# Dense attention: softmax sums from the same stationary tile as the values, sorted afterwards by 0/1 matmuls

## Chip, cores and metric

One core of one Trainium2 chip runs the whole program. The metric is the device time of one execution in microseconds (us).

## What is computed

Two transformer-like layers on x of (8, 256, 256). The change is in layer 0's attention, with 16 heads of 16 columns and a key mask:

```python
qh, kh, vh = proj(q, Wq, bq), proj(k, Wk, bk), proj(v, Wv, bv)   # (B, H, N, dk)
score = jnp.einsum('bhnd,bhmd->bhnm', qh, kh)
score = jnp.where(mask, jnp.float32(-1000000000.0), score)
attn = jax.nn.softmax(score, axis=-1)
x = jnp.einsum('bhnm,bhmd->bhnd', attn, vh)
return x.transpose(0, 2, 1, 3).reshape(B, N, D) @ Wo.T + bo
```

Here q is the normalised x and k, v come from a context of the same shape. Behind it follow a mixture of experts, a block-sparse attention (layer 1) and a second mixture; these stages keep their code.

## The kernel before

The program is five phases, one behind the other: `setup`, `attention` (dense), `mixture`, `attention` (sparse), `mixture`. Each phase has one program per engine, and every engine runs its program in order; semaphores (`wait_ge`, `then_inc`) tie them together. The dense attention has one step for each of the 8 batch items, i = 0 to 7. The steps are software pipelined: step i exponentiates and weighs item i, finds the score maxima of item i + 1, projects and splits the queries and keys of item i + 2, and finishes item i - 1. Within a step all engines count heads n = 0 to 15, and what each does at which head is written out by hand: `QUERIES` is at head 1, `KEYS` at 4, `VALUES` at 6, `MAXIMA` at 10, `OUTPUTS` (the weighted sums of four heads each, called rounds) at 7, 12, 15 and, for round 3, at head `LAST_OUTPUTS` = 3 of the next step, the output projection `PROJECT` at 8.

TensorE: `scores_q` (L1027) makes two score matmuls for each head of item i + 1 and adds the mask floor through an identity matmul (L1036, L1039); VectorE's `maximum` (L797, line L801) reduces them, and a score of head k waits until the maximum of head k - 2 is taken. `scores_k` (L1050, line L1059) makes the transposed scores of item i, ScalarE exponentiates them into one of eight buffers `pt` (L719), GpSimd multiplies the bits by 0 or 1 (`mask`, L471, line L477), and `outputs` (L1063) weighs the values. `queries` and `keys` (through `project`, L1004, line L1007) and `values` (L1019) are fp32 matmuls; each fp32 matmul shows as two instructions in the trace.

`outputs(b, p, r)` works on four heads at once, one for each 32-row strip of the result: its stationary tiles have 32 columns and sit side by side in the array. A pair of rounds shares one tile of PSUM: the stationary tile `vz` holds a head's 16 value columns at 0 to 15 or at 16 to 31 (even or odd round) and zeros beside them, so that both rounds add up into the same 256 columns. A second set of matmuls (`den` = 1) does the same with `den_ones`, ones instead of values, into the other 256 columns. VectorE's `normalise` (L813) takes the reciprocal of the sums and multiplies (L819, L823), once for each tile, that is twice an item: tile 0 at head 13 of the item's step, tile 1 at head 4 of the next step.

The queries and keys are split into three bf16 parts. ScalarE rounds (`high`, `middle`, L575 and L579), VectorE subtracts (`q_rest`, `k_rest`, L337; `q_low`, `k_low`, L343), SP stores the parts to DRAM and brings them back stacked (`store_parts`, `stack`, L358 to L377) for the scores of the next step. On ScalarE, head 4 holds in this order: the exponential, the issue of the expert weights' load, `k_high` (bias, L568, and rounding), and the second rounding of the queries. On VectorE, head 4 holds three maxima, the divide of tile 1, `q_rest` and `q_low`; head 5 `k_rest`; head 6 two maxima; head 7 `k_low`.

The array `c.wT[1]` (layer 1's turned weights) is written in the mixture that follows; until then nothing uses it.

Of the kernel before, what the change touches and what calls it, by code (L numbers as in the profile page):

```python
# [26 lines left out]
P = 128  # L27
# [77 lines left out]
def setup(nc, c, ins):  # L105
    F = c.first
    T0 = 2 * QT
    with ExitStack() as st:
# [76 lines left out]
        @block.vector  # L185
        def _(dve):
            nc.vector.memset(c.ones[:, :], 1.0).then_inc(s["ones"], 1)


            for n, block_, u, value in ((0, 0, 0, 1), (0, 1, 0, 1), (0, 0, 1, 0), (0, 1, 1, 0),  # L190
                                        (1, 0, 0, 0), (1, 1, 0, 0), (1, 0, 1, 1), (1, 1, 1, 1),
                                        (2, 0, 0, 1), (2, 1, 0, 0), (2, 0, 1, 0), (2, 1, 1, 1)):
                nc.vector.memset(c.den_ones[block_ * BLOCK:(block_ + 1) * BLOCK, n, u * DK:(u + 1) * DK], float(value))

            dve.wait_ge(F["mask"], 16)
            nc.vector.tensor_reduce(c.every[:, 0:T0], c.mask8[:, 0:T0, :], AX.X, ALU.min).then_inc(s["every"], 1)
            dve.wait_ge(s["every"], 1)
            nc.vector.tensor_scalar(c.keep[:, 0:T0], c.every[:, 0:T0], -1.0, 1.0, ALU.mult, ALU.add).then_inc(s["keep"], 1)
            nc.vector.tensor_scalar(c.depth[:, 0:T0], c.every[:, 0:T0], NEG, -NEG, ALU.mult, ALU.add).then_inc(s["keep"], 1)

            dve.wait_ge(F["x"], 16)
            for t in range(T0):
                nc.vector.bn_stats(c.stat[:, t, :], c.x[:, t, :]).then_inc(s["stat"], 1)
            dve.wait_ge(s["stat"], T0)
            for t in range(T0):
                nc.vector.bn_aggr(c.mv[:, t, :], c.stat[:, t, :]).then_inc(s["var"], 1)
            dve.wait_ge(s["var"], T0)
            v = c.mv[:, 0:T0, 1]
            nc.vector.tensor_scalar(v, v, LN_EPS, None, ALU.add).then_inc(s["eps"], 1)
            dve.wait_ge(s["root"], 1)  # L210
            inverse_root(nc, dve, s["rstd"], 0, c.rstd0[:, 0:T0], c.newton0[:, 0:T0], v)

            dve.wait_ge(s["cst"], 3)
            nc.vector.tensor_scalar(row[:, :], row[:, :], 4, 1, ALU.logical_shift_right, ALU.bitwise_and).then_inc(s["odd"], 1)
            dve.wait_ge(s["odd"], 1)
            nc.vector.tensor_copy(c.odd[:, :], row[:, :]).then_inc(s["odd"], 1)
# [22 lines left out]
def attention(nc, c, ins, layer):  # L239
# [9 lines left out]
    with ExitStack() as st:  # L249
# [32 lines left out]
        else:  # L282
            rec = sb("rec", [P, S], F32)
            counts = [sb(f"counts{p}", [P, KT * S], I32) for p in range(2)]
            fall = mp[32:33, 0, :]
            names += " counts every keep keepdiag floor item_ps item unseen_out bo_step bo_out"
            bo_part = c.bo_part
# [21 lines left out]
        OUTPUTS, LAST_OUTPUTS = ((7, 10, 15), 2) if sparse else ((7, 12, 15), 3)  # L309
        COUNT = 1  # L310
        REST, LOW = (4, 5), (4, 7)
        PROJECT = (12, 13) if sparse else (8, 8)
# [150 lines left out]
        def _(pool):  # L463
# [40 lines left out]
            for p in range(2):  # L504
                nc.gpsimd.memset(vz[p][:, :, :, :], 0.0).then_inc(s["cst"], 1)
            if sparse:
                nc.gpsimd.memset(m[:, :, :], 0.0).then_inc(s["mzero"], 1)
            if not sparse:
                pool.wait_ge(s["q_parts"], 1)
                pool.wait_ge(s["keep"], 2)  # L510
# [30 lines left out]
        def _(act):  # L541
# [58 lines left out]
            def round_out(b, r):  # L600

                act.wait_ge(s["o_ps"], ROUNDS * b + r + 1)
                if later(b) or r >= 2:
                    act.wait_ge(s["o"], ROUNDS * b + r - 1)
                nc.scalar.copy(sums[r % 2][:, :], ps_o[:, 1, :]).then_inc(s["o_out"], 1)
                nc.scalar.copy(out[r % 2][:, :], ps_o[:, 0, :]).then_inc(s["o_out"], 1)  # L606

            def load_weights(i):
# [105 lines left out]
            for i, p, has_max, has_prep in steps(act):  # L714
                for n in range(H):
# [27 lines left out]
                    if n == VALUES and has_max and sparse:  # L743
                        v_out(i + 1, 1 - p)
                    if n == LAST_OUTPUTS and later(i) and sparse:
                        round_out(i - 1, ROUNDS - 1)
# [4 lines left out]
            if sparse:  # L751
                round_out(B - 1, ROUNDS - 1)


        @block.vector
        def _(dve):
# [17 lines left out]
            def v_out(b, p):  # L774
# [4 lines left out]
                for t in range(KT):  # L779
                    for odd in range(2):  # L780
                        op = nc.vector.tensor_tensor(vz[p][:, t, odd:H:2, odd * DK:(odd + 1) * DK], v[:, t, odd:H:2, :],
                                                     c.bv[:, :].rearrange("p (h d) -> p h d", d=DK)[:, odd:H:2, :], ALU.add)
                    op.then_inc(s["v"], 1)

# [28 lines left out]
            def normalise(b, r, p):  # L813

                done = OUTS * b + r
                dve.wait_ge(s["o_ps"], ROUNDS * b + 2 * r + 2)
                if later(b) or r:
# [119 lines left out]
            for i, p, has_max, has_prep in steps(dve):  # L937
# [4 lines left out]
                for n in range(H):  # L942
# [5 lines left out]
                    if sparse:  # L948
                        if n >= 8:
                            invert(i, n // 4 - 2, n % 4)  # L950
                        elif later(i):
                            invert(i - 1, n // 4 + 2, n % 4)
                    elif n == LAST_OUTPUTS + 1 and later(i):
                        normalise(i - 1, OUTS - 1, 1 - p)
# [10 lines left out]
                    if n == VALUES + 1 and has_max and not sparse:  # L965
                        v_out(i + 1, 1 - p)
                    if n == OUTPUTS[1] + 1 and not sparse:
                        normalise(i, 0, p)
# [11 lines left out]
        def _(pe):  # L980
# [82 lines left out]
            def outputs(b, p, r):  # L1063
# [8 lines left out]
                if not sparse and not odd and later(b):  # L1072
                    pe.wait_ge(s["o"], OUTS * b + tile - 1)
                for den in range(2):
                    for t in range(KT):
                        for g in range(4):
# [4 lines left out]
                            else:  # L1081
                                out = ps_o[rows, tile, den * S:(den + 1) * S]

                                start, stop = t == 0 and not den and not odd, t == KT - 1 and bool(odd)
                            lhs = c.den_ones[:, 2 if sparse else odd, :] if den else vz[p][:, t, head(4 * r + g), :]
                            op = nc.tensor.matmul(out, lhs, rhs, start=start, stop=stop, tile_position=(0, 32 * g),  # L1086
                                                  skip_group_check=not sparse)
                op.then_inc(s["o_ps"], 1)

            def project_out(b, p, t, qf_count):  # L1090
# [110 lines left out]
            for i, p, has_max, has_prep in steps(pe):  # L1201
                prepared = i + 3 if has_prep else B
                for n in range(H):
# [16 lines left out]
                    if n in OUTPUTS:  # L1220
                        outputs(i, p, OUTPUTS.index(n))
                    for t in range(QT):
                        if n == PROJECT[t] and later(i):
                            project_out(i - 1, 1 - p, t, prepared)
                    if n == VALUES and has_max:
                        values(i + 1, 1 - p, prepared)
            outputs(B - 1, 1, ROUNDS - 1)

            pe.wait_ge(s["y"], B - 1)
# [687 lines left out]
def program(nc, ins, out):  # L1917
# [4 lines left out]
    with ExitStack() as st:  # L1922
# [12 lines left out]
        c.before, c.ones = sb("before", [P, P], BF16), sb("ones", [P, P], BF16)  # L1935
        c.den_ones = sb("den_ones", [P, 3, 2 * DK])
        c.odd = sb("odd", [P, 1])
# [56 lines left out]
```

## Time and profile before

| | |
|---|---|
| median of 3 runs | 1026.71 us (1021.74 to 1027.05) |
| profiled execution, its own time | 1022.73 us |
| its span | 1021.0 us |
| busy: TensorE matmuls, weight loads | 831.7 us, 628.1 us |
| busy: VectorE, ScalarE, GpSimd | 645.3, 457.2, 424.6 us |
| mean granted TensorE clock | 0.896 of 2.4 GHz |
| dense attention's steps | about 76 to 322 us of the span |

Times in the profile are us from the span's start. Line numbers (L1086) are those of the kernel before. PE is TensorE, PEld its weight loads, DVE VectorE, ACT ScalarE, POOL GpSimd, SP the DMA-issuing SyncE. In the order of time, a row has start, length, engine, line, operation, result and operands, shape, count, and in brackets how long the engine had stood idle and what ended it. Rows of one kind close together are merged into one.

### The profile page before, as it was taken

How to read it: one execution, taken by the hardware profiler on the slowest of the kernel's cores; microseconds unless marked ns; L12 is line 12 of the kernel's file. 1: busy time of each engine (PE TensorE's matmuls, PEld its weight loads, DVE VectorE, ACT ScalarE, POOL GpSimd, SP SyncE). 2: the span in 40 equal slices, each digit the busy share in tenths (PEclk: the TensorE clock that was granted, in tenths of full speed). 3: DMA queues.
4: the chain of work that ended last, by engine and by line, in shares of the span. 5: the costliest groups of instructions: out<-in, count | busy, mean ns of one | idle time of the engine just before them, and what ended most of it. 6: DMA issues, size and time to landing. Idle time of an engine off the chain costs nothing. (4 is left out here: it accounts for less than half of the span.)

```text
span 1021.0 us, 19967 instructions
## 1 busy us (share of the span) xinstructions
PE 831.7 (81%) x6406; PEld 628.1 (62%) x6407; DVE 645.3 (63%) x1350; ACT 457.2 (45%) x763; POOL 424.6 (42%) x412
## 2 busy tenths in 40 slices
PE   5448999999984869999955899999885639999954
PEld 4326656566542859999832566666553639999941
DVE  5456688887733632222258799999976756656657
ACT  4254434444341344444241666666562225555522
POOL 2104676656783022222121355556453015555522
PEclk9678999999997579999975999999997559999987
DMA  6604445445412201111066555554311202222235
GB/s 170 136 23 124 106 105 143 110 126 116 120 43 69 97 27 42 32 41 32 22 119 170 134 137 131 139 142 137 100 45 53 83 22 68 70 70 72 70 113 169
DMA packets 127715, 95.10 MB, mean 93 GB/s; under 512 B 15994, under 2 KB 120607, under 8 KB 127520
## 3 DMA queue, kind: packets, MB, share of 16 engines
q1 hardware_dynamic: 104976, 58.75, 23.3%
q10 hardware_dynamic: 17104, 20.25, 6.0%
q0 software_dynamic: 5568, 15.25, 5.0%
q8 instruction: 37, 0.61, 0.3%
q14 instruction: 30, 0.25, 0.1%
HBM read 66.88 MB, written 26.50 MB: 91 GB/s over the span
## 5 line engine op out<-in xcount | busy, mean ns | idle before, releaser
L719 ACT ACTIVATE a_pt<-ps 128x512 f32<-128x512 f32 x256 | 144.9, 598 | 162.5 <-PE ps L1059 146.0
L477 POOL TENSOR_TENSOR a_pt<-a_pt,a_counts 128x512 int32<-128x512 int32 x128 | 163.8, 1303 | 120.7 <-ACT a_pt L719 120.0
L801 DVE TENSOR_REDUCE a_m<-ps 128x2 f32<-128x512 f32 (+1 forms) x256 | 164.6, 680 | 53.7 <-PE ps L1039 35.7
L1036 PE MATMUL ps<-a_ks,a_qs 96*128 96x256 bf16 x512 | 115.1, 294 | 46.2 <-DVE a_m L801 21.8
L1839 PE MATMUL ps<-f_xsT,f_w 128*128 128x128 f32 x1232 | 150.8, 279 | 0.0
L1839 PEld LDWEIGHTS ps<-f_xsT,f_w 128*128 128x128 f32 x1232 | 146.2, 196 | 0.1
L1869 PE MATMUL ps<-w,f_hT 128*128 x616 | 142.8, 380 | 2.1 <-DVE f_y L1676 1.3
L1869 PEld LDWEIGHTS ps<-w,f_hT 128*128 128x128 f32 x616 | 112.6, 190 | 15.8 <-issue 2.9
L1649 DVE TENSOR_TENSOR f_hT<-ps,f_b 128x512 f32<-128x512 f32 (+1 forms) x58 | 50.2, 866 | 111.0 <-PE ps L1839 109.9
L830 DVE RECIPROCAL a_sums<-a_sums 128x128 f32<-128x128 f32 x128 | 112.8, 919 | 6.4 <-ACT a_out L606 6.4
L1059 PE MATMUL ps<-a_qs,a_ks 99*128 99x256 bf16 (+1 forms) x512 | 94.9, 277 | 18.3 <-ACT a_pt L719 11.0
L1036 PEld LDWEIGHTS ps<-a_ks,a_qs 96*128 96x128 bf16 x512 | 47.1, 101 | 94.5 <-DVE a_m L801 49.6
L1423 POOL DMA_INDIRECT f_xs<-normed,f_source x58 | 59.3, 1023 | 106.9 <-DVE f_source L1642 83.9
L1487 ACT COPY f_w<-w 128x1024 f32 (+1 forms) x58 | 76.6, 1325 | 26.7 <-issue 16.6
L1498 ACT ACTIVATE f_hT<-f_hT 128x512 f32<-128x512 f32 (+1 forms) x58 | 44.7, 770 | 88.8 <-DVE f_hT L1649 88.8
L1059 PEld LDWEIGHTS ps<-a_qs,a_ks 99*128 99x128 bf16 (+1 forms) x512 | 44.5, 99 | 52.6 <-ACT a_pt L719 22.8
L1086 PE MATMUL ps<-a_pt,a_vz 128*32 128x256 f32 x1024 | 70.9, 396 | 5.3 <-POOL a_pt L477 4.0
L1086 PE MATMUL ps<-a_pt,den_ones 128*32 128x256 f32 x1024 | 69.5, 390 | 0.0
L1039 PE MATMUL ps<-floor,identb 128*128 128x256 bf16 (+1 forms) x256 | 67.2, 291 | 0.0
L1438 POOL DMA_INDIRECT results<-f_y,f_target x39 | 40.1, 1027 | 57.4 <-DVE f_y L1676 57.4
L1438 POOL DMA_INDIRECT results<-y_carried,f_target x19 | 18.7, 986 | 104.3 <-DVE y_carried L1678 104.3
L485 POOL TENSOR_TENSOR a_sums<-a_sums,a_times 128x256 f32<-128x256 f32 x32 | 23.2, 726 | 91.9 <-DVE a_sums L830 91.7
(286 smaller groups left out, 1264.4 us busy)
## 6 DMA issues: line engine op xcount, KB each, us to landing
w<-in_L_ffn_W ACTq DMA_DIRECT2D x32, 512.0 KB, 4.1
parts<-a_parts SPq DMA_DIRECT2D x32, 384.0 KB, 3.0
a_qs<-parts SPq DMA_DIRECT2D x192, 64.0 KB, 2.8
a_ks<-parts SPq DMA_DIRECT2D x168, 64.0 KB, 2.9
normed<-f_xn SPq DMA_DIRECT2D x8, 512.0 KB, 3.3
w<-results SPq DMA_DIRECT2D x10, 256.0 KB, 6.5
ctx<-in_ctx SPq DMA_DIRECT2D x8, 256.0 KB, 3.3
ctx_carried<-in_ctx SPq DMA_DIRECT2D x8, 256.0 KB, 4.2
```

Source lines behind the costliest of these rows:

```text
L477: nc.gpsimd.tensor_tensor(bits, bits, counts[p][:, :], ALU.mult).then_inc(s["p"], 1)
L719: nc.scalar.activation(pt[:, n % PB, :], ps_st[:, n % 2, :], ACT.Exp).then_inc(s["p" if sparse else "exp"], 1)
L801: nc.vector.tensor_reduce(dst, src, AX.X, ALU.max).then_inc(s["max"], 1)
L830: nc.vector.reciprocal(quarter, quarter).then_inc(s["rec"], 1)
L1036: op = nc.tensor.matmul(ps_s[:, n % 2, t * S:(t + 1) * S], qs[p][0:SROWS, head(n), t * P:(t + 1) * P], ks[p][0:SROWS, head(n), :], start=T ...
L1039: op = nc.tensor.matmul(ps_s[:, n % 2, t * S:(t + 1) * S], c.identb[:, :], c.floor[:, bass.ds(QT * b + t, 1), :].rearrange("p o k -> p (o ...
L1059: op = nc.tensor.matmul(ps_st[:, n % 2, t * S:(t + 1) * S], ks[p][0:KROWS, head(n), t * P:(t + 1) * P], qs[p][0:KROWS, head(n), :], start= ...
L1086: op = nc.tensor.matmul(out, lhs, rhs, start=start, stop=stop, tile_position=(0, 32 * g), skip_group_check=not sparse)
L1423: nc.gpsimd.indirect_dma_start(out=xs[q][:, :], out_offset=None, in_=xn_dram[:, :], in_offset=bass.IndirectOffsetOnAxis(ap=source[:, j:j + ...
L1487: nc.scalar.copy(w1[p][:, :], c.w1[:, bass.ds(e * (KT * F), KT * F)]).then_inc(s["w1"], 1)
L1839: op = nc.tensor.matmul(ps_h[p][:, f * P:(f + 1) * P], w1[p][:, k * F + f * P:k * F + (f + 1) * P], xsT[p][:, k, :], start=k == 0, stop=k ...
L1869: op = nc.tensor.matmul(ps_y, hT[p][:, f, :], c.w2[:, bass.ds(e * (FT * D) + f * D, D)], start=f == 0, stop=f == FT - 1)
```

## The change

In the dense attention `vz` is filled with ones instead of zeros, and all heads' values go to columns 0 to 15. One set of matmuls then gives, strip by strip, 16 rows of weighted values and 16 rows of sums, even and odd rounds in separate halves of the 512 columns. ScalarE copies the tile to SBUF (`mixed_out`), and four full-array fp32 matmuls with 0/1 stationary matrices (`pick_rows`) sort it back into the old arrangement: values in the first 256 columns, sums in the second. `normalise` then waits for these. The copies stand at heads 13 (tile 0) and 4 of the next step (tile 1), the sorting at heads 14 and 5, the divide at heads 14 and 5. The 0/1 matrices are made once on GpSimd, in the still unused `c.wT[1]`. `den_ones` shrinks to the one version that the sparse attention uses.

```diff
@@ setup
-            for n, block_, u, value in ((0, 0, 0, 1), (0, 1, 0, 1), (0, 0, 1, 0), (0, 1, 1, 0),
...
-                nc.vector.memset(c.den_ones[block_ * BLOCK:(block_ + 1) * BLOCK, n, u * DK:(u + 1) * DK], float(value))
+            for block_, u, value in ((0, 0, 1), (1, 0, 0), (0, 1, 0), (1, 1, 1)):
+                nc.vector.memset(c.den_ones[block_ * BLOCK:(block_ + 1) * BLOCK, u * DK:(u + 1) * DK], float(value))
@@ attention
+            spare = c.wT[1][:, 0, :, :].rearrange("p k e -> p (k e)")
+            pick = spare.rearrange("p (d o g h e) -> p d o g h e", d=2, o=2, g=4, h=2)
+            mixed = [c.wT[1][:, 1 + n, :, :].rearrange("p k e -> p (k e)") for n in range(2)]
...
+        MIXED, PICKED, DIVIDED = (13, 4), (14, 5), (14, 5)
@@ GpSimd
-                nc.gpsimd.memset(vz[p][:, :, :, :], 0.0).then_inc(s["cst"], 1)
+                nc.gpsimd.memset(vz[p][:, :, :, :], float(not sparse)).then_inc(s["cst"], 1)
...
+                nc.gpsimd.memset(spare, 0.0).then_inc(s["pick"], 1)
+                pool.wait_ge(s["pick"], 1)
+                halves = c.ident[:, :].rearrange("p (g h e) -> p g h e", g=4, h=2)
+                for den in range(2):
+                    for odd in range(2):
+                        nc.gpsimd.tensor_copy(pick[:, den, odd, :, odd, :], halves[:, :, den, :]).then_inc(s["pick"], 1)
@@ ScalarE
+            def mixed_out(b, tile):
+                act.wait_ge(s["o_ps"], ROUNDS * b + 2 * tile + 2)
+                if later(b):
+                    act.wait_ge(s["picked"], OUTS * (b - 1) + tile + 1)
+                nc.scalar.copy(mixed[tile], ps_o[:, tile, :]).then_inc(s["mixed"], 1)
...
+                    if not sparse and n == MIXED[0]:
+                        mixed_out(i, 0)
+                    if not sparse and n == MIXED[1] and later(i):
+                        mixed_out(i - 1, 1)
...
+                mixed_out(B - 1, 1)
@@ VectorE
                 for t in range(KT):
-                    for odd in range(2):
-                        op = nc.vector.tensor_tensor(vz[p][:, t, odd:H:2, odd * DK:(odd + 1) * DK], v[:, t, odd:H:2, :],
...
+                    nc.vector.tensor_tensor(vz[p][:, t, :, 0:DK], v[:, t], c.bv[:, :].rearrange("p (h d) -> p h d", d=DK), ALU.add
+                                            ).then_inc(s["v"], 1)
...
-                dve.wait_ge(s["o_ps"], ROUNDS * b + 2 * r + 2)
+                dve.wait_ge(s["picked"], done + 1)
...
-                    elif n == LAST_OUTPUTS + 1 and later(i):
+                    elif n == DIVIDED[1] and later(i):
                         normalise(i - 1, OUTS - 1, 1 - p)
...
-                    if n == OUTPUTS[1] + 1 and not sparse:
+                    if n == DIVIDED[0] and not sparse:
                         normalise(i, 0, p)
@@ TensorE
-                for den in range(2):
+                for den in range(1 + sparse):
...
-                                out = ps_o[rows, tile, den * S:(den + 1) * S]
-                                start, stop = t == 0 and not den and not odd, t == KT - 1 and bool(odd)
-                            lhs = c.den_ones[:, 2 if sparse else odd, :] if den else vz[p][:, t, head(4 * r + g), :]
+                                out = ps_o[rows, tile, odd * S:(odd + 1) * S]
+                                start, stop = t == 0, t == KT - 1
+                            lhs = c.den_ones[:, :] if den else vz[p][:, t, head(4 * r + g), :]
...
+            def pick_rows(b, tile):
+                if isinstance(b, int) and b == 0 and tile == 0:
+                    pe.wait_ge(s["pick"], 5)
+                pe.wait_ge(s["mixed"], OUTS * b + tile + 1)
+                for den in range(2):
+                    for odd in range(2):
+                        op = nc.tensor.matmul(ps_o[:, tile, den * S:(den + 1) * S],
+                                              spare[:, (2 * den + odd) * P:(2 * den + odd + 1) * P],
+                                              mixed[tile][:, odd * S:(odd + 1) * S], start=odd == 0, stop=odd == 1)
+                op.then_inc(s["picked"], 1)
...
+                    if not sparse and n == PICKED[0]:
+                        pick_rows(i, 0)
+                    if not sparse and n == PICKED[1] and later(i):
+                        pick_rows(i - 1, 1)
...
+                pick_rows(B - 1, 1)
```

## Rows read from the trace of the kernel before

**Rows 1.** Windows, 200 to 225 us: busy time (instructions), clock, DMA.
```profile
core 0: us, PE busy (x) PEld busy (x) DVE busy (x) ACT busy (x) POOL busy (x), PEclk, DMA share, GB/s
200.00:225.00 25.00, 22.99 (x216) 15.95 (x214) 19.81 (x25) 11.72 (x22) 16.52 (x13) 1.00 0.43 112
```

**Rows 2.** Order of time on VectorE, 204 to 236 us (start, length, ...).
```profile
204.69 2.68 DVE L801 TENSOR_REDUCE a_m<-ps 128x2 f32<-128x512 f32 x4
...
222.32 1.28 DVE L801 TENSOR_REDUCE a_m<-ps 128x2 f32<-128x512 f32 x2
...
231.21 1.76 DVE L819 RECIPROCAL a_rec<-ps 128x256 f32<-128x256 f32 x1 [0.84 <-PE ps L1086]
...
233.34 2.62 DVE L761 TENSOR_SCALAR a_xn<-x,mv,rstd 128x256 f32 x2
...
235.89 2.68 DVE L801 TENSOR_REDUCE a_m<-ps 128x2 f32<-128x512 f32 x4
```

**Rows 3.** Order of time on TensorE, 203 to 218 us.
```profile
203.79 0.28 PE L1036 MATMUL ps<-a_ks,a_qs 96*128 96x256 bf16 x1 [0.47 <-DMA a_ks<-parts]
...
211.93 1.07 PE L1086 MATMUL ps<-a_pt,a_vz 128*32 128x256 f32 x16
...
212.81 1.05 PE L1086 MATMUL ps<-a_pt,den_ones 128*32 128x256 f32 x16
...
213.79 0.28 PE L1036 MATMUL ps<-a_ks,a_qs 96*128 96x256 bf16 x1
...
215.87 1.89 PE L1007 MATMUL ps<-a_cT,wT 128*128 128x256 f32 x8
...
217.60 0.38 PE L1059 MATMUL ps<-a_qs,a_ks 99*128 99x256 bf16 x2
```

**Rows 4.** Order of time on ScalarE and VectorE, 217 to 222 us.
```profile
217.80 0.84 ACT L568 ACTIVATE a_kf<-ps,bk 128x256 f32<-128x256 f32 x2 [1.13 <-PE ps L1007]
...
219.30 0.62 ACT L579 CAST a_parts<-a_qf 128x512 bf16<-128x512 f32 x1
...
220.02 0.69 DVE L343 TENSOR_TENSOR a_parts<-a_qf,a_parts 128x512 bf16<-128x512 f32 x1 [0.76 <-ACT a_parts L579]
...
220.63 1.77 DVE L337 TENSOR_TENSOR a_kf<-a_kf,a_parts 128x512 f32<-128x512 f32 x1
```

**Rows 5.** Groups by form, 0 to 300 us: ScalarE's copy, GpSimd's multiply.
```profile
L552 ACT COPY a_cT<-ps 128x512 f32<-128x512 f32 x6 | 3.6, 602 | 0.2 <-PE ps L984 0.2
...
L512 POOL TENSOR_TENSOR w<-ident,keep 128x1536 bf16<-128x1536 f32 x1 | 2.8, 2752 | 9.0 <-DVE a_parts L343 9.0
```

**Rows 6.** Order of time on TensorE and ScalarE, 230 to 234 us, behind round 1.
```profile
230.98 0.39 PE L1059 MATMUL ps<-a_qs,a_ks 99*128 99x256 bf16 x2
...
231.12 2.17 ACT L719 ACTIVATE a_pt<-ps 128x512 f32<-128x512 f32 x4 [1.63 <-PE ps L1086]
```

**Rows 7.** Order of time: GpSimd's masks at the end, TensorE's last ones half.
```profile
285.72 28.38 POOL L477 TENSOR_TENSOR a_pt<-a_pt,a_counts 128x512 int32<-128x512 int32 x23 [1.85 <-ACT a_pt L719]
...
315.64 1.95 PE L1086 MATMUL ps<-a_pt,den_ones 128*32 128x256 f32 x16
```

**Rows 8.** Order of time on TensorE: two pauses (in brackets, with what ended them).
```profile
99.83 0.39 PE L1036 MATMUL ps<-a_ks,a_qs 96*128 96x256 bf16 x1 [2.27 <-DVE a_m L801]
...
585.47 0.39 PE L1059 MATMUL ps<-a_qs,a_ks 104*128 104x256 bf16 x2 [1.64 <-DMA a_qs<-a_mp]
```

**Rows 9.** Windows of TensorE: busy time, granted clock, DMA.
```profile
core 0: us, PE busy (x), PEclk, DMA share, GB/s
...
99.00:99.50 0.50, 0.00 (x0) 0.87 0.29 83
...
106.00:106.50 0.50, 0.50 (x9) 0.81 0.53 58
...
314.00:315.00 1.00, 0.85 (x12) 0.70 0.00 0
...
317.00:318.00 1.00, 1.00 (x10) 0.59 0.00 0
```

More of the change, by code:

```diff
@@ L187, in _ @@
             nc.vector.memset(c.ones[:, :], 1.0).then_inc(s["ones"], 1)
-            for n, block_, u, value in ((0, 0, 0, 1), (0, 1, 0, 1), (0, 0, 1, 0), (0, 1, 1, 0),
-                                        (1, 0, 0, 0), (1, 1, 0, 0), (1, 0, 1, 1), (1, 1, 1, 1),
-                                        (2, 0, 0, 1), (2, 1, 0, 0), (2, 0, 1, 0), (2, 1, 1, 1)):
-                nc.vector.memset(c.den_ones[block_ * BLOCK:(block_ + 1) * BLOCK, n, u * DK:(u + 1) * DK], float(value))
+            for block_, u, value in ((0, 0, 1), (1, 0, 0), (0, 1, 0), (1, 1, 1)):
+                nc.vector.memset(c.den_ones[block_ * BLOCK:(block_ + 1) * BLOCK, u * DK:(u + 1) * DK], float(value))
             dve.wait_ge(F["mask"], 16)
@@ L283, in attention @@
             rec = sb("rec", [P, S], F32)
+            spare = c.wT[1][:, 0, :, :].rearrange("p k e -> p (k e)")
+            pick = spare.rearrange("p (d o g h e) -> p d o g h e", d=2, o=2, g=4, h=2)
+            mixed = [c.wT[1][:, 1 + n, :, :].rearrange("p k e -> p (k e)") for n in range(2)]
             counts = [sb(f"counts{p}", [P, KT * S], I32) for p in range(2)]
             fall = mp[32:33, 0, :]
-            names += " counts every keep keepdiag floor item_ps item unseen_out bo_step bo_out"
+            names += " pick mixed picked counts every keep keepdiag floor item_ps item unseen_out bo_step bo_out"
             bo_part = c.bo_part
@@ L752, in _ @@
                 round_out(B - 1, ROUNDS - 1)
+            else:
+                mixed_out(B - 1, 1)
         @block.vector
@@ L779, in v_out @@
                 for t in range(KT):
-                    for odd in range(2):
-                        op = nc.vector.tensor_tensor(vz[p][:, t, odd:H:2, odd * DK:(odd + 1) * DK], v[:, t, odd:H:2, :],
-                                                     c.bv[:, :].rearrange("p (h d) -> p h d", d=DK)[:, odd:H:2, :], ALU.add)
-                    op.then_inc(s["v"], 1)
+                    nc.vector.tensor_tensor(vz[p][:, t, :, 0:DK], v[:, t], c.bv[:, :].rearrange("p (h d) -> p h d", d=DK), ALU.add
+                                            ).then_inc(s["v"], 1)
             def q_rest(b):
@@ L1227, in _ @@
             outputs(B - 1, 1, ROUNDS - 1)
+            if not sparse:
+                pick_rows(B - 1, 1)
             pe.wait_ge(s["y"], B - 1)
@@ L1935, in program @@
         c.before, c.ones = sb("before", [P, P], BF16), sb("ones", [P, P], BF16)
-        c.den_ones = sb("den_ones", [P, 3, 2 * DK])
+        c.den_ones = sb("den_ones", [P, 2 * DK])
         c.odd = sb("odd", [P, 1])
```

## The prediction

> **What bounds the kernel now.** The change touches the dense attention alone (76 to 322 us of the span), so I first took the busy time by stretches there: TensorE is busy 22.99 of 25 us, VectorE 19.81, GpSimd 16.52, ScalarE 11.72, at full clock [rows 1]. That invites the sum "fewer matmuls, less time". The order in time tells what really closes a step. Each step repeats after 31.20 us: VectorE's first maximum of a step starts at 204.69 and again at 235.89 [rows 2]. Going back from 235.89, VectorE works without a gap: the token normalisation at 233.34, the divide of this step (reciprocal at 231.21), which waited for TensorE's weighted sum. Before it stand maxima 11 and 12 (222.32), behind `k_rest`, which waited for the rounding of the keys on ScalarE, and that for TensorE's keys, to which the step's first scores lead. So the period is a ring through VectorE, TensorE and ScalarE: TensorE and VectorE take turns in it, and a step costs what this ring costs. A second ring is nearly as long: the scattered copies of the low keys end in a wait of only 0.47 us at the step's first scores [rows 3].
>
> **The change part by part.**
>
> *Ones matmuls removed.* Per round eight column-tiled fp32 matmuls (16 instructions) go: values start at 211.93, ones at 212.81, so 0.88 us each [rows 3]; four rounds, 3.5 us a step. The ones now ride in columns 16 to 31 of `vz`, which cost nothing more, since that stationary tile had 32 columns before.
>
> *Sorting added on TensorE.* `pick_rows` is four 128x128 by 128x256 fp32 matmuls, the form and number of `keys`: 215.87 to 217.60, 1.73 us [rows 3]. The form is the same, so I take it; at half clock it is twice that. Twice a step: 3.5 us. TensorE's work is therefore about unchanged (-0.06 us a step). What decides is where the new waits stand.
>
> *Tile 1, at head 5* (times as in the rows; what comes earlier for all is counted apart). ScalarE copies the mixed tile at head 4, but behind exp 4, the keys' bias (217.80) and rounding and the queries' second rounding (219.30 to 219.92) [rows 4]. The copy has 128x512 fp32 from PSUM; the same form takes 602 ns [rows 5]: it ends at 220.52. TensorE, done with `keys` and one scores group at about 218, waits from there to 220.62 (0.10 us of handing over, as between 219.92 and the VectorE row at 220.02). Queued behind that wait are scores 11 and 12, `values` and round 0. The sort ends at 222.35; VectorE sees it 0.23 us later (as 230.98 to 231.21, [rows 6, 2]), at 222.58. Before, the divide of tile 1 stood ahead of `q_rest`, in VectorE's idle time while ScalarE was rounding; that cover is lost. Now it stands ahead of `k_rest`, and takes 2.13 us (231.21 to 233.34). `k_rest` thus starts at 224.71 instead of 220.63: +4.1 us. Maxima 11 and 12 follow it, and `k_low`, whose store and twelve scattered copies on SP's queue all move with it. Against this the ones half of round 3 at head 3 is gone ahead of `keys`: -0.9.
>
> *Tile 0, at heads 13 and 14.* Round 1 ends 0.88 us earlier, so exps 12 and 13 start at 230.24 (231.12 less 0.88) and, at 0.54 us each (four in 2.17, [rows 6]), end at 231.32; copy to 231.92; TensorE waits, with the last scores, round 2 and the next step's first scores behind it; sort 232.02 to 233.75; reciprocal at 233.98 instead of 231.21: +2.8. The token normalisation and the next step's maxima follow on VectorE, so all of it is on the ring. The low-key copies come 3.2 us late (4.1 less 0.9), the ring 6.0, so they stay covered.
>
> *Ring.* -0.9 + 4.1 + 2.8 = +6.0 us in each full step. Steps 1 to 4 are full: 24.0. Step 0 has no tile before it: +2.8. Step 5 keeps -0.9 + 4.1 = +3.2; its late divide is covered, because no tokens are normalised after it. Step 6 has no keys to round: the copy comes right behind exp 4, so sort and copy (1.73 + 0.60, and some 0.5 for exp) less 0.9: about +2. From there GpSimd's masking works without a break for 28.38 us [rows 7], which hides step 7. The tail: one copy, one sort, three handings over, less a ones half that ran at half clock in 1.95 us [rows 7]: 0.60 + 1.73 + 0.43 - 1.9 = +0.9 with the sort at full clock, +2.6 at half; I take 1.6. Sum: 2.8 + 24.0 + 3.2 + 2 + 1.6 = +33.6 us.
>
> *Clock.* TensorE now stands still longer. At head 5 from about 218.0 to 220.62: 2.6 us. At a step's start: the sort ends at 233.75, then scores, round 2 and two score pairs (about 2.1 us) to 235.9, while the first maximum ends only at 239.3 (233.98 + 2.13, then 2.55 from 233.34 to 235.89, then 0.67): 3.5 us. In this trace a pause of 2.27 us was followed by half clock (1.2 GHz) from 99.4 to 106.2, and one of 1.64 us by none; another spell lasted from about 314.4 to 317.6 [rows 8, 9]. Both new pauses lie above the one that fell. A short spell of 3.4 us costs 1.7 us where TensorE is the path, as it is after the first pause (scores, queries, round 3, keys); after the second only the sort itself is certainly on it, 0 to 1.73, taken 0.9. Five steps have both: 5 x (1.7 + 0.9) = +13. Bounds: 0 if the clock holds, and 5 x (3.4 + 1.7) = +25.5 if every spell lasts 6.8 us. The Trainium skill (TensorE: Matmul & The Clock Gate, section "HAM oscillation — how this bites in real kernels") says that matmul bursts parted by waits in every iteration start at the lower clock again and again. By that rule each step pays, the upper bound's 1082; the trace agrees for the 2.27 us pause and shows none that repeats.
>
> *What costs nothing.* `pick` is filled on GpSimd by one memset and four small copies; GpSimd comes to them in the 9.0 us in which it waits for the first queries' parts ahead of its 2.75 us multiply [rows 5], and is not needed again before the first mask. Without that cover it would be some 2 us once, the length of that multiply at most. Eight small VectorE memsets fewer stand ahead of a wait for the mask's DMA and count as 0. `v_out` moves the same elements in two instructions instead of four. ScalarE's two copies (1.2 us a step) find it idle half of the time [rows 1]; later masks are swallowed by GpSimd's own idle third ahead of the unbroken stretch. The tiled sparse attention keeps its instructions.
>
> **Against its own time.** The profiled execution took 1022.73 us (span 1021.0); the median of the runs shown is 1026.71, which is 4 us above it, and these runs spread over 5.3 us (0.5%), about what a measurement can tell from no change. 1022.7 + 33.6 + 13 = 1069.
>
> **Rivals.**
> - *The clock holds.* Same ring, no spells: 1056. For it: TensorE is still busy about three quarters of a step, and 1.64 us did no harm. Against: 2.6 and 3.5 us are longer than 2.27.
> - *TensorE's own work sets the time.* Then -0.06 us a step: 1022, no change. For it: 92% busy. Against: the ring runs through waits on both sides. It decides if the copies are done when TensorE comes to the sorts.
> - *Faster.* If both sorts and the divide of tile 1 stay off the ring, the two ones halves on it are all that is left: -1.8 us in six steps, 1012. It decides if ScalarE gives the copy at head 4 before the key rounding is through, so that the divide still falls into VectorE's idle time; the order of its queue speaks against it.
> - *Half of it.* The ring loses only the tile 0 part (+2.8 - 0.9 in six steps, with the tail): about 1036.
>
> **How the numbers follow.** Forecast with spells 0.50, clock holds 0.30, half 0.07, no change 0.07, faster 0.06. Slower by over 0.5%: 0.87; within 0.5%: 0.07; faster by over 0.5%: 0.06. The likeliest case gives 1069. The range reaches down past the case without spells, by 8 us for chain terms that overlap better than I have it (1048), and up to every spell long, with the tail at its upper end (1083): only the three small rivals are left out.
>
> **What would show it.** Right: the dense step lengthens from 31.2 to 37 us or more; TensorE waits for a ScalarE copy for over 2 us before the sort at head 5 and about 1 us before the one at head 14; the divide stands right ahead of `k_rest`; TensorE waits for VectorE's first maxima by over 3 us at each step's start; granted clock below 1.00 between 110 and 290 us, where it is full now; the ones groups of the dense form gone, a full-array group of 64 matmuls (128 instructions) there. Wrong: if the step keeps its 31 us, if the sorts show no wait before them, or if the sort's matmuls cost clearly other than 1.73 us for four.

## The result, and the profile after

The changed kernel takes 1055.16 us (median of 4 runs, 1049.19 to 1057.8) against 1026.53 for the kernel before beside it (4 runs): ratio 1.0281, 95% interval 1.0224 to 1.0339. It is slower, inside the forecast range and 14 us below the forecast of 1069. The profiled execution took 1049.19 us (span 1047.2, which is 26.2 more than before). Line numbers of the rows are now those of the changed kernel.

TensorE's work is as before (831.7 us then), and it waits more. From the page of the changed kernel, first section, and its windows at the place in the step that answers to [rows 1]:

```profile
PE 834.2 (80%) x6021; PEld 636.1 (61%) x6023; DVE 632.3 (60%) x1326; ACT 465.7 (44%) x779; POOL 424.5 (41%) x417
```

```profile
core 0: us, PE busy (x) PEld busy (x) DVE busy (x) ACT busy (x) POOL busy (x), PEclk, DMA share, GB/s
249.81:274.81 25.00, 20.26 (x160) 14.97 (x162) 16.11 (x22) 9.56 (x18) 13.46 (x11) 1.00 0.32 100
```

Groups of TensorE by form, 76 to 350 us, changed kernel (busy time, mean ns | idle before): the weighted values, the sorts and, for comparison, the value projections. The ones groups of the dense form are gone (512 instructions, 35.1 us before); the sorts are 128 instructions at 392 ns, as the fp32 projections are, and 20.2 us of waiting for ScalarE's copy (L621) stand before them.

```profile
L1105 PE MATMUL ps<-a_pt,a_vz 128*32 128x256 f32 x512 | 35.1, 393 | 1.9 <-POOL a_pt L479 1.9
...
L1116 PE MATMUL ps<-wT 128*128 128x256 f32 x128 | 31.9, 392 | 20.2 <-ACT wT L621 20.2
...
L1042 PE MATMUL ps<-wT,a_cT 128*128 128x256 f32 x56 | 13.2, 379 | 0.0
```

One step of the changed kernel without a fall of the clock, in the order of time, on TensorE: sort of tile 0 and the pause at the step's start, then keys, sort of tile 1, values, round 0. It answers to [rows 3].

```profile
248.99 1.99 PE L1116 MATMUL ps<-wT 128*128 128x256 f32 x8 [0.57 <-ACT wT L621]
...
255.23 0.28 PE L1055 MATMUL ps<-a_ks,a_qs 96*128 96x256 bf16 x1 [2.03 <-DVE a_m L820]
...
264.81 1.89 PE L1026 MATMUL ps<-a_cT,wT 128*128 128x256 f32 x8
...
269.28 1.99 PE L1116 MATMUL ps<-wT 128*128 128x256 f32 x8 [2.36 <-ACT wT L621]
...
272.23 1.89 PE L1042 MATMUL ps<-wT,a_cT 128*128 128x256 f32 x8
...
274.27 1.07 PE L1105 MATMUL ps<-a_pt,a_vz 128*32 128x256 f32 x16
```

The same step on ScalarE (answers to [rows 4]): the copy of the mixed tile is the fourth in the queue behind the keys.

```profile
266.74 0.84 ACT L576 ACTIVATE a_kf<-ps,bk 128x256 f32<-128x256 f32 x2 [1.13 <-PE ps L1026]
267.61 0.62 ACT L583 CAST a_parts<-a_kf 128x512 bf16<-128x512 f32 x1
268.13 0.61 ACT L587 CAST a_parts<-a_qf 128x512 bf16<-128x512 f32 x1
268.65 0.58 ACT L621 COPY wT<-ps 128x512 f32<-128x512 f32 x1
```

And on VectorE (answers to [rows 2, 4]): first divide, token normalisation, first maxima; then `q_low`, the divide of tile 1, `k_rest`, maxima 11 and 12, `k_low`; the next divide of tile 0.

```profile
251.02 1.76 DVE L838 RECIPROCAL a_rec<-ps 128x256 f32<-128x256 f32 x1 [3.53 <-PE ps L1116]
...
253.16 1.42 DVE L782 TENSOR_SCALAR a_xn<-x,mv,rstd 128x256 f32 x2
254.50 2.68 DVE L820 TENSOR_REDUCE a_m<-ps 128x2 f32<-128x512 f32 x4
...
268.85 0.69 DVE L345 TENSOR_TENSOR a_parts<-a_qf,a_parts 128x512 bf16<-128x512 f32 x1 [2.77 <-ACT a_parts L587]
271.31 1.76 DVE L838 RECIPROCAL a_rec<-ps 128x256 f32<-128x256 f32 x1 [1.77 <-PE ps L1116]
...
273.45 1.48 DVE L339 TENSOR_TENSOR a_kf<-a_kf,a_parts 128x512 f32<-128x512 f32 x1
274.85 1.28 DVE L820 TENSOR_REDUCE a_m<-ps 128x2 f32<-128x512 f32 x2
276.04 0.82 DVE L345 TENSOR_TENSOR a_parts<-a_kf,a_parts 128x512 bf16<-128x512 f32 x1
...
286.42 1.76 DVE L838 RECIPROCAL a_rec<-ps 128x256 f32<-128x256 f32 x1 [3.53 <-PE ps L1116]
```

From reciprocal to reciprocal this step takes 35.40 us. In the kernel before a step took 31.20 (200.01 to 231.21). Split at the same places:

| stretch | before | after | difference | forecast |
|---|---|---|---|---|
| reciprocal to first maxima | 4.68 | 3.48 | -1.20 | 0 |
| first maxima to maximum 11 (holds tile 1's sort) | 17.63 | 20.35 | +2.7 | +3.2 |
| maximum 11 to reciprocal (holds tile 0's sort) | 8.89 | 11.57 | +2.7 | +2.8 |
| step | 31.20 | 35.40 | +4.2 | +6.0 |

The first line is one instruction pair, the token normalisation. It took 2.62 us at the start at 233.34 [rows 2] (at the one in the table 2.13 us, behind 0.42 us of standing still) and takes 1.42 here: that is the whole -1.20. GpSimd's masks lay beside all of it before, to 237.09, and now end at 254.11, after 0.95 us of it. GpSimd before, then after:

```profile
228.32 8.77 POOL L477 TENSOR_TENSOR a_pt<-a_pt,a_counts 128x512 int32<-128x512 int32 x7 [1.76 <-ACT a_pt L719]
```

```profile
245.45 8.66 POOL L479 TENSOR_TENSOR a_pt<-a_pt,a_counts 128x512 int32<-128x512 int32 x7 [1.77 <-ACT a_pt L734]
```

Three groups of VectorE by form tell the same over the steps. Before (110 to 285 us), then after (110 to 300 us); the columns are busy time, mean ns | idle before:

```profile
L761 DVE TENSOR_SCALAR a_xn<-x,mv,rstd 128x256 f32 x8 | 10.0, 1284 | 0.5 <-issue 0.4
L343 DVE TENSOR_TENSOR a_parts<-a_kf,a_parts 128x512 bf16<-128x512 f32 x5 | 8.9, 1786 | 0.0
L337 DVE TENSOR_TENSOR a_kf<-a_kf,a_parts 128x512 f32<-128x512 f32 x5 | 8.9, 1771 | 0.0
```

```profile
L339 DVE TENSOR_TENSOR a_kf<-a_kf,a_parts 128x512 f32<-128x512 f32 x5 | 7.2, 1439 | 0.0
L782 DVE TENSOR_SCALAR a_xn<-x,mv,rstd 128x256 f32 x8 | 5.0, 660 | 0.5 <-issue 0.4
...
L345 DVE TENSOR_TENSOR a_parts<-a_kf,a_parts 128x512 bf16<-128x512 f32 x5 | 4.1, 824 | 0.0
```

The clock, changed kernel (the column after POOL is the granted clock): a fall after the pause at the start of one step, none after the same pause at the start of the step shown above.

```profile
core 0: us, PE busy (x) PEld busy (x) DVE busy (x) ACT busy (x) POOL busy (x), PEclk, DMA share, GB/s
181.00:181.50 0.50, 0.20 (x2) 0.20 (x3) 0.50 (x2) 0.00 (x0) 0.00 (x0) 1.00 0.48 142
182.00:182.50 0.50, 0.50 (x4) 0.36 (x4) 0.50 (x1) 0.00 (x0) 0.00 (x0) 0.50 0.51 144
...
186.00:186.50 0.50, 0.50 (x6) 0.46 (x4) 0.50 (x2) 0.09 (x1) 0.00 (x0) 1.00 0.00 0
...
256.50:257.00 0.50, 0.50 (x7) 0.50 (x6) 0.50 (x2) 0.21 (x1) 0.00 (x0) 1.00 0.47 138
258.00:258.50 0.50, 0.50 (x7) 0.37 (x5) 0.47 (x1) 0.35 (x1) 0.50 (x1) 1.00 0.05 14
```

Of ten new pauses (five steps with two each) two were followed by half clock in this execution, both at a step's start, each for 3.4 us (182.0 to 185.5 and 219.5 to 223.0). These two steps take 36.96 and 36.97 us, the ones without a fall 35.34 and 35.40 (the first, shorter before too, 34.70): a fall costs 1.6 us.

The end, on GpSimd, answers to [rows 7]: the same 23 masks without a break in the same time, 25.0 us later than before.

```profile
310.74 28.42 POOL L479 TENSOR_TENSOR a_pt<-a_pt,a_counts 128x512 int32<-128x512 int32 x23 [1.84 <-ACT a_pt L734]
```

The 26.2 us add up, but for rounding: +0.5 to tile 0's first reciprocal, +19.3 in steps 1 to 4 (two falls of the clock in it, 3.2), +4.2 in step 5, +1.0 from there to the unbroken masks, +0.3 from their end to the last reciprocal, +0.8 behind it.

### The profile page after: what moved, and what is told of

It reads as the page before. It is cut to its first block and busy times, and to the rows that moved or that the text cites. A ratio compares the mean times of both kernels' runs of the same rounds, so it can differ in the third digit from the quotient of the medians.

```text
span 1047.2 us, 19212 instructions
## 1 busy us (share of the span) xinstructions
PE 834.2 (80%) x6021; PEld 636.1 (61%) x6023; DVE 632.3 (60%) x1326; ACT 465.7 (44%) x779; POOL 424.5 (41%) x417
## 5 line engine op out<-in xcount | busy, mean ns | idle before, releaser
L838 DVE RECIPROCAL a_rec<-ps 128x256 f32<-128x256 f32 x16 | 28.1, 1758 | 55.3 <-PE ps L1116 55.3
```

## Experiments

The kernel before ran beside each of three groups of runs, at 1023.59 us (the first four experiments), 1025.28 (the next four) and 1025.45 (the last three). "Step" is the time from tile 0's reciprocal to the next; where all full steps of a profile have a fall of the clock, the 1.6 us are taken off, and what is left is an estimate.

**The changed kernel again** (`after_again`).

> The changed kernel once more, unaltered, for its profile and times beside the others. In the first profile the dense steps (reciprocal of tile 0 to the next) are 34.7, 35.3, 37.0, 37.0 and 35.4 us, against 31.2 before; the two long ones each hold a spell of half TensorE clock. Theory (a ring through VectorE, TensorE and ScalarE sets the step, and a spell costs about 1.6 us in it): 1049 to 1058 us, with steps of 35.3 us where the clock holds and about 37 where it falls, and the total following the number of spells. Rival (the clock has no part in it): the long steps stand in the same places, whatever the clock.

1054.97 us, ratio 1.0313 (1.028 to 1.0346). Steps of 35.39 us without a fall and 36.9 to 36.96 with one; the first, 34.70 in the first profile, takes 36.35 with one. There are five falls instead of two (at 125.5, 149.5, 221.5, 259 and 303 us), 3.4 us each. The one at 125.5 follows a wait of 2.36 us at head 5, the next three follow waits of 1.97 to 2.02 us at a step's start. The profiled time less 1.6 for each fall is 1046.6, and 1046.0 in the first profile: the kernel's order costs the same, the number of falls differs.

**Tile 1's sort one head earlier** (`tile1_early`).

```diff
-        MIXED, PICKED, DIVIDED = (13, 4), (14, 5), (14, 5)
+        MIXED, PICKED, DIVIDED = (13, 3), (14, 4), (14, 5)
```

> The changed kernel with ScalarE's copy of tile 1 at head 3 and its sort at head 4, right behind the keys; the divide stays at head 5. Same work on every engine. Ring theory: TensorE's wait of 2.36 us for the copy goes, the sort ends about 233.0 in the rows of the changed kernel, the divide starts behind q_low at about 234.1 instead of 236.0, so k_rest and all behind it come 1.9 us earlier: 33.5 us a step, about 10 us in all, 1043 to 1048. Rival (the added sorting matmuls are the cost, 1.73 us twice a step, wherever they stand): no change, 1050 to 1058.

1043.07 us, ratio 1.0183 (1.0147 to 1.0218). The steps take 34.3 to 34.4 with one fall each, so 32.7 without: 2.6 us less than the changed kernel (35.35), nearly all of the 2.7 that tile 1 had cost, and 0.8 below the step that was expected. In the order of time on VectorE (this kernel) the divide still stands ahead of `k_rest`, but right behind `q_low` and without a wait: from the start of the keys on TensorE (192.44 here) to `k_rest` it is 6.77 us instead of 8.64, the 1.9 that were expected. Most of the rest is `k_rest` itself, which takes 0.87 us instead of 1.48:

```profile
196.47 0.69 DVE L345 TENSOR_TENSOR a_parts<-a_qf,a_parts 128x512 bf16<-128x512 f32 x1 [2.77 <-ACT a_parts L587]
197.08 1.75 DVE L838 RECIPROCAL a_rec<-ps 128x256 f32<-128x256 f32 x1
...
199.21 0.87 DVE L339 TENSOR_TENSOR a_kf<-a_kf,a_parts 128x512 f32<-128x512 f32 x1
```

**Tile 0's round, sort and divide earlier** (`tile0_early`).

```diff
-        OUTPUTS, LAST_OUTPUTS = ((7, 10, 15), 2) if sparse else ((7, 12, 15), 3)
-        MIXED, PICKED, DIVIDED = (13, 4), (14, 5), (14, 5)
+        OUTPUTS, LAST_OUTPUTS = ((7, 10, 15), 2) if sparse else ((7, 9, 15), 3)
+        MIXED, PICKED, DIVIDED = (9, 4), (11, 5), (12, 5)
```

> The changed kernel with round 1 at head 9 instead of 12 and tile 0's copy at head 9, sort at head 11, divide at head 12; tile 1 as it was. Same work on every engine. Ring theory: the divide of tile 0 no longer starts 3.5 us after VectorE has become free (251.0 instead of about 249), so the next step's normalisation and first maxima come about 2 us earlier: 33.4 us a step, 1041 to 1047 in all. The scattered copies of the low keys, which land about 0.9 us before TensorE needs them now, would be the next to wait. Rival (the sorting work is the cost): no change, 1050 to 1058.

1049.7 us, ratio 1.0268 (1.023 to 1.0305): a miss. VectorE's wait before the reciprocal falls from 3.53 to 1.06 us, but the step only from 35.35 to 34.25. The token normalisation takes 2.25 to 2.75 us again, because the masks that follow the earlier exponentials now stand beside it. VectorE, then GpSimd, same kernel:

```profile
210.36 1.76 DVE L838 RECIPROCAL a_rec<-ps 128x256 f32<-128x256 f32 x1 [1.06 <-PE ps L1116]
...
212.99 2.25 DVE L782 TENSOR_SCALAR a_xn<-x,mv,rstd 128x256 f32 x2 [0.41 <-issue]
```

```profile
208.85 7.51 POOL L479 TENSOR_TENSOR a_pt<-a_pt,a_counts 128x512 int32<-128x512 int32 x6 [0.33 <-ACT a_pt L734]
```

**Both earlier** (`both_early`): both edits, so MIXED, PICKED, DIVIDED = (9, 3), (11, 4), (12, 5).

> Both moves together. Ring theory: they stand in different parts of the ring and add up, 35.3 - 1.9 - 2.0 = 31.4 us a step, about the step of the kernel before (31.2): 1022 to 1035 us, with the divide ahead of k_rest (0.9 us gained and about 1.8 to 2.1 lost there) what is left. Rival (sorting work is the cost): 1050 to 1058. A second rival (TensorE would fall to half clock whatever the order): 1035 to 1045.

1034.72 us, ratio 1.0114 (1.0083 to 1.0145). Steps of 31.58 and 31.78 us without a fall, 33.35 with one. The 31.58 is the first step; for the others the two gains add up: 2.6 and 1.1 make 3.7, measured 35.35 - 31.78 = 3.57.

**No copies** (`no_copy`): ScalarE's copies are left out and TensorE sorts a constant tile, so sort and divide keep their places and the wait for ScalarE goes; the weighted values and their sums are missing from the result.

```diff
-                    if not sparse and n == MIXED[0]:
-                        mixed_out(i, 0)
-                    if not sparse and n == MIXED[1] and later(i):
-                        mixed_out(i - 1, 1)
...
-                mixed_out(B - 1, 1)
...
-                pe.wait_ge(s["mixed"], OUTS * b + tile + 1)
```

> The changed kernel without ScalarE's two copies a step: the sorts stay, with the same matmuls at the same heads, but they sort a constant tile and wait for nothing (the values' sums are left out of the result). It parts the waiting from the work. Ring theory: at head 5 the sort starts right behind the scores instead of 2.36 us later, and the divide starts when q_low is done, about 1.9 us earlier; at head 14 the sort starts 0.6 to 0.7 us earlier. 35.3 - 2.6 = 32.7 us a step, 1036 to 1043 in all. Rival (the sorting matmuls are the cost): no change, 1050 to 1058.

1040.75 us, ratio 1.0141 (1.0112 to 1.017). No step of this profile is free of a fall: the first takes 33.41 us, the others 35.09, 35.41 (its fall lasts 6.8 us), 34.48 and 34.22. The last two, less 1.6, give about 32.7, as was expected. By this estimate the wait for the copies is some 2.6 of the 4.2 us, with what follows from it on VectorE (`k_rest` falls to 0.86 us, the token normalisation rises to between 1.75 and 1.98); that the sorts and the divide, in their places, are the rest is argued.

**Short masks, kernel before** (`before_short_mask`): GpSimd's multiply takes 32 of 512 columns, the other 480 stay unmasked.

```diff
-                bits = pt[:, n % PB, :].bitcast(I32)
-                nc.gpsimd.tensor_tensor(bits, bits, counts[p][:, :], ALU.mult).then_inc(s["p"], 1)
+                bits = pt[:, n % PB, 0:32].bitcast(I32)
+                nc.gpsimd.tensor_tensor(bits, bits, counts[p][:, 0:32], ALU.mult).then_inc(s["p"], 1)
```

> The kernel before with GpSimd's mask multiply on 32 of 512 columns only (most of the mask is left out). Theory of the smaller loss (VectorE's SBUF-to-SBUF instructions are held up by GpSimd's while both run; in the changed kernel they no longer meet): the two token normalisations take 0.4 us each instead of 1.3, k_rest and k_low 0.69 instead of 1.77 and 1.79. The step shrinks by about 2.2 us (then the scattered copies of the low keys bound it), 29.0 us, and the end, where GpSimd ran for 28.4 us without a break, by several more: 1000 to 1012. Rival (those durations come from something else): the same durations, and a step of 31.2 us.

1008.03 us, ratio 0.983 (0.9801 to 0.9858). The suspected cause is confirmed; groups of VectorE by form, 110 to 285 us, this kernel, beside the three rows of before above:

```profile
L337 DVE TENSOR_TENSOR a_kf<-a_kf,a_parts 128x512 f32<-128x512 f32 x5 | 3.7, 742 | 0.0
...
L343 DVE TENSOR_TENSOR a_parts<-a_kf,a_parts 128x512 bf16<-128x512 f32 x5 | 3.4, 674 | 0.0
...
L761 DVE TENSOR_SCALAR a_xn<-x,mv,rstd 128x256 f32 x8 | 3.0, 410 | 0.5 <-issue 0.4
```

The size in the step was a miss: 30.04 us, 1.16 less, where 2.2 were expected. VectorE, now sooner, waits for TensorE's scores before its first maxima, where it had no wait [rows 2], and TensorE is busy for 28.46 of the step's 30.05 us:

```profile
195.69 2.69 DVE L801 TENSOR_REDUCE a_m<-ps 128x2 f32<-128x512 f32 x4 [0.52 <-PE ps L1039]
```

```profile
core 0: us, PE busy (x) PEld busy (x) DVE busy (x) ACT busy (x) POOL busy (x), PEclk, DMA share, GB/s
191.79:221.84 30.05, 28.46 (x270) 19.02 (x268) 21.42 (x37) 13.60 (x26) 4.40 (x16) 1.00 0.49 124
```

In that step TensorE never stands still for more than 0.42 us. So it has little left to give; that its own work now sets the step, at about 30.0 us and 1.2 below the ring, is argued from this and not shown by a run of its own.

**Short masks, changed kernel** (`after_short_mask`), the same edit.

> The changed kernel with the same shortened mask multiply. Theory as for the kernel before: less is to be had here, since VectorE meets GpSimd less: normalisations 0.73 instead of 0.92 to 1.42 a pair, k_rest 0.69 instead of 1.39 to 1.48; about -1.3 us a step where the clock holds, 34.0 us, 1040 to 1050 in all. Against the kernel before with short masks that is +5 us a step, where the two whole kernels differ by 4.2. Rival: no change in either.

1041.22 us, ratio 1.0144 (1.0115 to 1.0174). The step without a fall is 34.24 us: 1.1 less than with full masks, with 0.72 us for the token normalisation pair and 0.68 for `k_rest`. Against the kernel before with short masks that is 4.2 us a step, as much as with full masks, where 5 were expected: the kernel before came down to 30.04 us only, not to 29.0.

**Pauses filled** (`after_warm`): useless small matmuls in the pause ahead of the sort of tile 1 and in the one at the step's start.

```diff
+            def warm(bank, free, count, times):
+                pe.wait_ge(free, count)
+                for _ in range(times):
+                    nc.tensor.matmul(bank[:, 0:P], c.identb[:, :], c.identb[:, :], start=True, stop=True)
...
+                            if not sparse and k == 1 and later(i):
+                                warm(M1, s["m_parts"], i + 1, 28)
...
+                        warm(ps_o[:, 0, :], s["o"], OUTS * i - 1, 32)
```

> The changed kernel with small matmuls of no use in TensorE's two long pauses (28 of 128 columns behind the second scores of a step, 32 ahead of the sort at head 5), 1.6 and 1.8 us of work inside pauses of 2.0 and 2.4 us. If the pauses let the clock fall and each fall costs 1.6 us: no spell at half clock in the dense steps, each 35.3 us, 1045 to 1050 in all, and the runs closer together than the 1049 to 1058 of the changed kernel. Rival (the spells cost nothing on the ring, or the extra matmuls delay what follows): 1053 or more.

1048.31 us, ratio 1.0216 (1.0186 to 1.0245). Full clock from 103.5 us to 338.5, steps of 34.96 to 35.59. The two unfilled medians are 1054.97 and 1055.16, with ratios of 1.0313 and 1.0281: the falls are worth about 7 us by the medians and up to 10 by the ratios.

**Early tile 0 with short masks** (`tile0_early_short`): the edits of `tile0_early` and of the short masks together.

> The sorts, the outputs and the divide of tile 0 at heads 9 to 12, as in the run before that did so, and GpSimd masking only 32 of each tile's 512 columns (the other 480 are left unmasked, so the sums are not those of the reference). Theory A: the early tile 0 gains what the trace of the changed kernel shows of its wait (2.5 us between the last first maxima and the reciprocal), and lost most of it only because GpSimd's masks again lay over the token normalisation and the key work. With the masks short, that loss is gone: the step without a spell of low clock goes from 34.24 us (changed kernel, short masks) to about 32.0, between 31.6 and 32.4; the two token normalisations stay at 0.7 us each. Total 1026 to 1036 us. Rival B: the early tile 0 gains only 1.1 us a step whatever GpSimd does, because something else on the ring, such as the later scores, takes over: step 33.1 us, total about 1036 to 1042.

1036.47 us, ratio 1.0114 (1.0089 to 1.0139). The total lies at the lower end of the rival's range (1036 to 1042), just beyond the theory's (1026 to 1036). Steps of 34.0 us (the first 35.0) with one fall each; less 1.6 that is 32.4, some 1.85 below the 34.24 of short masks alone, where the same move gained 1.1 under full masks. This estimate lies at the upper end of what the overlap theory gave (31.6 to 32.4) and under the rival's 33.1. No step here is free of a fall, and under short masks alone a fall made a step 1.5 to 2.1 us longer, so the 32.4 can be 0.5 off. By it the overlap ate most of the difference; between 1.85 and the 2.5 us of shorter wait some 0.6 stay open.

**Both earlier, and the tokens normalised at head 8** (`both_early_tokens`). VectorE normalises the next step's tokens in its idle time, no longer between the reciprocal and the first maxima.

```diff
-                if has_prep:
+                if has_prep and sparse:
...
+                    if not sparse and n == 8 and i + 3 < B:
+                        norm_tokens(i + 3)
```

> The changed kernel with sorts, outputs and divides of both tiles early (as in the run before that did both), and the token normalisation of the next step moved from the step's start, where VectorE has it between a reciprocal and the first maxima of the next step, to head 8, where VectorE waits. Theory A: the stretch from tile 0's reciprocal to the next maxima, 4.7 us, loses the two normalisations (2.2 to 2.7 us under GpSimd's masks), and TensorE's pause at the step's start (1.78 us) goes to nothing; then TensorE's own work bounds the step as in the kernel before with short masks (30.0 us), so the step without a spell is 30.0 to 30.8 us instead of 31.7, and no spells of low clock fall at the step's start. Total 1012 to 1024 us, so level with the kernel before or up to 1.5% faster. Rival B: the ring is held by what comes through ScalarE, so the idle time moves elsewhere and the step stays at 31.5 us or above: total 1026 to 1036 us.

1024.56 us (12 runs), ratio 0.9991 (0.9974 to 1.0007): level with the kernel before, and just above the 1012 to 1024 that were expected. Steps of 30.25 to 30.43 us, as expected (30.0 to 30.8), full clock from 105.5 to 292.5; the normalisation takes 1.04 us at its new place, where VectorE then waits for TensorE again. VectorE, this kernel:

```profile
192.00 1.04 DVE L782 TENSOR_SCALAR a_xn<-x,mv,rstd 128x256 f32<-128x256 f32 x2
...
197.45 1.76 DVE L838 RECIPROCAL a_rec<-ps 128x256 f32<-128x256 f32 x1 [1.18 <-PE ps L1120]
...
200.86 2.69 DVE L820 TENSOR_REDUCE a_m<-ps 128x2 f32<-128x512 f32 x4 [1.19 <-PE ps L1062]
```

The steps are 0.8 us shorter than before, and the time is still not below. At the end TensorE waits 3.20 us for a mask and runs its last round and sort at half clock, the sort in 3.78 us instead of 1.99; the last reciprocal comes at 317.76, at 317.65 in the kernel before.

**The kernel before with the tokens at head 8** (`before_tokens`), the control for it.

> The kernel before with nothing changed but the token normalisation of the next step moved from the step's start to head 8. It is the control of the run with both tiles early and the tokens moved. Theory A: in the kernel before VectorE is the first to set the step (31.2 us), and TensorE's own work bounds it at about 30.0 us as the run of the kernel before with short masks showed, so the move gives 0.3 to 1.2 us a step over six steps: 1017 to 1024 us. Rival B: the normalisation displaces as much at head 8 as it frees at the step's start, because VectorE has no idle time there: step 31.2 us, 1022 to 1027 us.

1024.38 us (12 runs), ratio 0.9989 (0.9972 to 1.0006): no change that can be told, within the rival's range, though the step falls from 31.2 us to 30.5 to 30.85. So the changed work, well placed, is neither dearer nor cheaper than the old: 1024.56 against 1024.38.

## Why the prediction was right, and where its sum was off

*Direction and bound.* Right: TensorE's matmuls cost the same (834.2 against 831.7 us), and the step grew through the ring: moving the copies and sorts within it gives the time back. One reading was loose: `k_rest` itself waited for nothing; the 0.76 us of waiting stand before `q_low`, for the rounding of the queries that is queued behind the keys' [rows 4]. The rival in which TensorE's own work sets the time was near in one respect: with VectorE faster by 1.2 us a step TensorE was busy for 28.46 of 30.05 us (`before_short_mask`).

*Sorting's price.* Right: 392 ns an instruction, 1.99 us from first start to last end, against 1.89 for the keys.

*Tile 1, head 5.* Right in mechanism: TensorE waits 2.36 us for the copy (forecast 2.6), which is queued behind the three ScalarE operations named, and the divide stands right ahead of `k_rest`. The stretch grew by 2.7, not 3.2: the keys start 0.87 earlier in it (forecast 0.9), `k_rest` starts 3.9 later behind them (4.1) and is itself 0.29 shorter (1.77 to 1.48). `tile1_early` undoes nearly all of it with one head's shift.

*Tile 0, heads 13 and 14.* Right: +2.7 against +2.8, though the wait ahead of the sort is 0.57 us, where about 1 was named.

*Ring.* Mis-sized: +6.0 a step forecast, +4.2 measured. The prediction added the sort's delays to VectorE's other durations as if those stayed, but the later divides moved VectorE's token and key work out from beside GpSimd's masks, and it ran faster: 1.20 us in the token normalisation, 0.29 in `k_rest`. The other 0.3 of the 1.8 are the sorts' delays, 0.2 at tile 1 and 0.1 at tile 0. With short masks the same instructions of the kernel before fall to 0.4 and 0.7 us, and `tile0_early` gets the long normalisation back. Four full steps: 24.0 forecast, 16.1 measured without the falls (19.3 less 3.2). So the step did not reach the 37 us named as a sign, but for the two steps with a fall (36.96 and 36.97).

*The other steps.* Step 0 came out at +0.5, and at +1.5 in the second profile (forecast 2.8), step 5 at +4.2 (3.2), step 6 at +1.0 up to the masks (2). Steps 6 and 7 end behind the unbroken masks, as said. The tail is +0.3 and +0.8 behind it, forecast 1.6.

*Clock.* Mis-sized: +13 forecast for ten falls at two prices. A fall costs about the 1.7 taken for the first pause behind either: 1.6 us at a step's start, where 0.9 was taken, and 1.65 at head 5 (first step, 36.35 against 34.70). But only two fell in the first profile (3.2 us), five in the second, and filling the pauses gave 7 to 10 us (`after_warm`). The pause at the step's start is 2.03 us, where 3.5 and, as a sign, over 3 were named; 1.2 of the difference is the shorter token normalisation. In the first profile no fall followed the 2.36 us pauses at head 5, and after the 2.03 us pauses it fell twice and otherwise not; in the second one fall followed the pause at head 5 and three the one at a step's start. What the Trainium skill (TensorE: Matmul & The Clock Gate, section "HAM oscillation — how this bites in real kernels") tells of matmul bursts that start at the lower clock in every iteration is told of waits for DMA longer than the waits here. Taken as a rule for these pauses, as for the upper bound of 1082, it would have every step pay; here two of ten pauses did in one execution, and four of ten in the other (its fifth fall is at 303 us, behind these steps). What decides in a given step stays open.

*Rivals.* "The clock holds" gave 1056, nearest to the measured 1055, but by a sum that did not happen: its ring is some 10 us too long (33.6 against 26.2 less 3.2), and the clock did fall. With the pauses filled the same order takes 1048. The forecast itself is in the same case: its ring was some 10 us and its clock term 5 to 10 us too large, and the measured time lies in the range because the range also took in the case without falls. That the time lies beside that sum, and 14 us from the forecast, is in part luck.

## What to carry to other kernels

Before adding a delay to a chain, ask which engine's work will then lie beside which: durations read from a trace hold only as long as the overlap does. A result that passes through another engine's queue should be asked for ahead of that queue's unrelated work: one head earlier was worth 12 of the 29 us here, both tiles early 20, and with the tokens moved the whole loss was gone. And matmuls replaced one for one are no gain where a ring of waits sets the step.

## Of the hardware

Some of VectorE's operations on SBUF depend on what GpSimd does: `k_rest` took 0.74 us with short masks and 1.77 beside full ones, `k_low` 0.67 and 1.79, a token normalisation 0.41 and 1.28. Others do not: the maxima, which read PSUM, kept 0.685 us, and the statistics of the tokens, which read one SBUF operand and write SBUF, kept 0.42 us each, though in the kernel before they stand beside the masks from 228.32 to 237.09 shown above:

```profile
228.86 0.75 DVE L840 BATCH_NORM_STATS2 stat<-x  x2
```

The Trainium skill (SBUF — State Buffer, section "SBUF: two separate sides") names a port pair that VectorE and GpSimd share under an exclusive lock, so that one of two instructions waits until the other ends; on VectorE's side it names instructions with two SBUF inputs and those in a mode that uses both ports. The trace agrees in size: a mask lasts 1.24 us (28.42 for 23), and the excess of 1.03 us on `k_rest` and 1.12 on `k_low` fits within one. That it is this lock no run here shows.

In the changed kernel's two profiles each fall of the clock inside the steps lasted 3.4 us (without the copies one lasted 6.8), and the same program had two in one execution (1049.19 us) and five in another (1054.63).
